# Combine weights of a mixture of experts: spread by GpSimd copies instead of by TensorE products

### What does this kernel compute?

```python
def gnn(x, adj):                                   # x: normalised
    h = (1.0 + eps) * x + einsum('bnm,bmd->bnd', adj, x)
    return relu(h @ W1 + b1) @ W2 + b2             # 128 -> 256 -> 128

def moe(tokens):                                   # tokens: normalised
    probs = softmax(tokens @ router_w.T)
    rw, re = top_k(probs, 2)
    rw = rw / rw.sum(-1, keepdims=True)
    combine = zeros((N, 8)).at[arange(N)[:, None], re].set(rw)
    out = tokens
    for e in range(8):
        h = gelu(tokens @ w1[e] + mb1[e])          # 128 -> 128
        out = out + combine[:, e:e+1] * (h @ w2[e] + mb2[e])
    return out

x = x + gnn(layernorm(x), adj)
x = x + moe(layernorm(x))
```

### What does the change do?

The weights of all four token tiles and eight experts lie side by side in one 128 x 128 tile (four copies: rounded, remainder, rounded, whole), and one transpose takes it to PSUM. ScalarE copies the rows of the whole weights to c_whole, a DMA writes those 32 rows of 128 into a single row of 4096 on one partition (c_row), and GpSimd copies each expert's 512 values to all 128 partitions (c_bc). The product on VectorE reads c_bc, in SBUF, where it read bankC. The bias of the way down becomes four products, one for each token tile. The arithmetic of the weights goes from VectorE to GpSimd, and z is made by two instructions over the whole group where there were four. g_sb holds all eight experts; the transposes of adj get the two PSUM banks that bankC had. The ways down of a group are all taken in the next iteration, and the output one iteration later still; each engine's order is new.

```diff
-        g_sb = sb("g_sb", [P, DEPTH, TOK])
+        c_whole = sb("c_whole", [P, P])
+        c_row = sb("c_row", [1, E * TOK])
+        c_bc = sb("c_bc", [P, E, TOK])
+        g_sb = sb("g_sb", [P, E, TOK])
...
+            def flatten(i):
+                sp.wait_ge(c_whole_ready, i.count(1, 1))
+                after(sp, cb_ready, i.count(E, 0))
+                sp.dma_start(c_row[0:1, :], c_whole[WHOLE * PART:(WHOLE + 1) * PART, :]).then_inc(c_flat, 16)
...
+            def gap_first(n):
+                pool.wait_ge(top_ready, n.count(1, 1))
+                nc.gpsimd.tensor_tensor(gap[:], top[:, :, 0], top[:, :, 1], ALU.subtract).then_inc(gap_ready, 1)
+                pool.wait_ge(first_ready, n.count(1, 1))
+                step(n, 1, nc.gpsimd.tensor_tensor(tilt[:], first_e[:], wide(half[:]), ALU.add))
+            def combine_weights(n):
+                pool.wait_ge(th_ready, n.count(1, 1))
+                step(n, 2, nc.gpsimd.tensor_tensor(tilt[:], tilt[:], wide(th[:]), ALU.mult))
+                step(n, 3, nc.gpsimd.tensor_tensor(tilt[:], tilt[:], wide(plus[:]), ALU.add))
+                pool.wait_ge(chosen_ready, n.count(1, 1))
+                after(pool, cT_ps, n.count(1, 0))
+                step(n, 4, nc.gpsimd.tensor_tensor(c_parts[:, WHOLE].rearrange("p e t -> p t e"), tilt[:], chosen[:],
+                                                   ALU.mult))
...
+            def broadcast(i, experts):
+                if 0 in experts:
+                    pool.wait_ge(c_flat, i.count(16, 16))
+                after(pool, gc_ready, i.count(E, max(experts) + 1 - E))
+                after(pool, cb_ready, i.count(E, min(experts)))
+                nc.gpsimd.tensor_tensor(pool_cell[:], half[:, 0:2], half[:, 2:4], ALU.add)
+                for e in experts:
+                    nc.gpsimd.partition_broadcast(c_bc[:, e, :], c_row[0:1, e * TOK:(e + 1) * TOK]).then_inc(cb_ready, 1)
...
             def iteration(i):
+                b, n, f = i.at(-1), i.at(1), i.at(2)
+                broadcast(b, range(3, 7))
+                if not opened(n, 2):
+                    add_bias(n)
+                gap_first(i)
+                broadcast(b, range(7, 8))
+                combine_weights(i)
+                residual(i)
+                ln1_rstd(f)
+                add_self(nc.gpsimd, pool, f)
+                ln2_rstd(n)
+                broadcast(i, range(3))
...
+            def z_centre(n):
+                nc.vector.tensor_tensor(z[:], x1[:], over_features(mv2[:, :, 0]), ALU.subtract).then_inc(z_centred, 1)
+            def z_scale(n):
+                nc.vector.tensor_tensor(z[:], z[:], over_features(rs2[:]), ALU.mult).then_inc(z_ready, 1)
...
             def weigh(i, e):
                 dve.wait_ge(g_ready, i.count(E, e + 1))
-                dve.wait_ge(cb_ps, i.count(E, e + 1))
+                dve.wait_ge(cb_ready, i.count(E, e + 1))
                 after(dve, lo_ready, i.count(E, e + 1 - DEPTH))
-                nc.vector.tensor_tensor(gc[:, e % DEPTH, :], g_sb[:, e % DEPTH, :], bankC[e % 2][:],
+                nc.vector.tensor_tensor(gc[:, e % DEPTH, :], g_sb[:, e, :], c_bc[:, e, :],
                                         ALU.mult).then_inc(gc_ready, 1)
...
-                for t in range(T):
-                    last = nc.tensor.transpose(bankO[:, t * P:(t + 1) * P], c_parts[:, t, :], ident[:])
-                last.then_inc(cT_ps, 1)
+                nc.tensor.transpose(bankO[:, 0:P], c_parts[:].rearrange("p r e t -> p (r e t)"),
+                                    ident[:]).then_inc(cT_ps, 1)
-            def spread(i, e):
-                pe.wait_ge(cT_ready, i.count(1, 1))
-                after(pe, gc_ready, i.count(E, e))
-                for q in range(2):
-                    mm(bankC[q][:], sel[:, e + q, :], cT[:], True, True).then_inc(cb_ps, 1)
...
-                    mm(bankY[:], mb2[:], cT[:], True, False)
+            def bias(i):
+                pe.wait_ge(cT_ready, i.count(1, 1))
+                for t in range(T):
+                    mm(bankY[:, t * P:(t + 1) * P], mb2[:, t, :], cT[:], False, False)
```

More of the change, by code:

```diff
@@ L69, in gnn_moe_block @@
     DEPTH = 4
-    ROW_TILE = 32
-    CR = 2 * ROW_TILE
+    PARTS = 4
+    HIGH, LOW, AGAIN, WHOLE = range(PARTS)
+    PART = E * T
+    assert PARTS * PART == P
     x_rows = x.rearrange("g (c p) d -> p (g c) d", p=P)
@@ L91, in gnn_moe_block @@
         eps1 = sb("eps1", [P, 1])
+        one = sb("one", [P, 1])
         half = sb("half", [P, T])
+        plus = sb("plus", [P, T])
         minus = sb("minus", [P, T])
@@ L167, in gnn_moe_block, with starts @@
         bankH = [psum(f"bankH{j}", [P, TOK]) for j in range(2)]
-        bankC = [psum(f"bankC{j}", [P, TOK]) for j in range(2)]
+        bankT = [psum(f"bankT{g}", [P, TOK]) for g in range(GG)]
         bankY = psum("bankY", [P, TOK])
         class LoopBanks:
-            adj, agg, hidden, result = (bankA, bankB), bankA, (bankB, bankA), bankB
+            agg, hidden, result = bankA, (bankB, bankA), bankB
         class StartBanks:
-            adj, agg, hidden, result = bankH, bankC[0], (bankC[1], bankY), bankY
+            agg, hidden, result = bankH[0], (bankH[1], bankY), bankY
+        def starts(n):
+            return n.k is None and n.c == 1
         def banks_of(n):
-            return StartBanks if n.k is None and n.c == 1 else LoopBanks
+            return StartBanks if starts(n) else LoopBanks
         small_weights = sem("small_weights")
@@ L223, in gnn_moe_block @@
         lg_ps = sem("lg_ps")
+        lg_copied = sem("lg_copied")
         lg_ready = sem("lg_ready")
+        top_ready = sem("top_ready")
+        first_ready = sem("first_ready")
+        top_cut = sem("top_cut")
+        rest_ready = sem("rest_ready")
+        chosen_ready = sem("chosen_ready")
         gap_ready = sem("gap_ready")
         th_ready = sem("th_ready")
-        top_step = sem("top_step")
+        route_step = sem("route_step")
         cT_ps = sem("cT_ps")
+        c_whole_ready = sem("c_whole_ready")
         cT_ready = sem("cT_ready")
-        cb_ps = sem("cb_ps")
+        c_flat = sem("c_flat")
+        cb_ready = sem("cb_ready")
         h_ps = sem("h_ps")
@@ L240, in gnn_moe_block, with run, opened, absent @@
         o_stored = sem("o_stored")
-        CLEARED, DIAG, CONSTS, SMALL_SETUPS, SETUPS, TOP_STEPS = 6, 8, 13, 7, 11, 9
+        CLEARED, DIAG, CONSTS, SETUPS, ROUTE_STEPS = 8, 10, 11, 7, 6
         block = ctx.enter_context(nc.Block())
[L246 to L261, removed]
+        def run(eng, iteration):
+            for c in range(4):
+                iteration(Step(None, c))
+            with eng.Fori(0, (GROUPS - 6) // 2) as k:
+                iteration(Step(k, 4))
+                iteration(Step(k, 5))
+            for c in range(GROUPS - 2, GROUPS + 2):
+                iteration(Step(None, c))
+        def opened(s, groups):
+            return s.k is None and s.c < groups
+        def absent(s):
+            return s.k is None and not 0 <= s.c < GROUPS
         def after(eng, what, count):
@@ L305, in _ @@
             sp.wait_ge(pool_const, CLEARED)
-            for row in (0, E, ROW_TILE, ROW_TILE + E):
-                sp.dma_start(mb2_sb[row:row + E, :], mb2_rows).then_inc(b2_rows, 16)
+            for part in (HIGH, LOW, AGAIN):
+                for t in range(T):
+                    sp.dma_start(mb2_sb[part * PART + t:(part + 1) * PART:T, t, :], mb2_rows).then_inc(b2_rows, 16)
             def iteration(i):
+                a, f = i.at(-2), i.at(2)
                 if i.k is not None:
@@ L313, in iteration @@
                     sp.lower_val(i.count(GG, GG))
[L314 to L319, removed]
+                    sp.lower_val(i.count(1, -1))
+                    sp.lower_val(i.count(E, 0))
+                if not absent(f):
+                    x_view, adj_view = rows(f, x_rows), rows(f, adj_rows)
+                if not absent(a):
+                    out_view = rows(a, out_rows)
+                if not absent(f):
                     sp.wait_ge(xb_ready, i.count(1, 1))
@@ L324, in iteration @@
                     sp.wait_ge(adjT_ps, i.count(GG, GG))
[L325 to L331, removed]
+                    load(f, x_view, adj_view)
+                if not absent(a):
+                    store(a, out_view)
+                if not absent(i):
+                    flatten(i)
+            run(sp, iteration)
             sp.wait_ge(o_stored, 16 * GROUPS)
@@ new lines, in combine_weights @@
+            def combine_weights(n):
+                if absent(n):
+                    return
+                pool.wait_ge(th_ready, n.count(1, 1))
[5 more added lines that the diff above has]
+                                                   ALU.mult))
+                whole = c_parts[:, WHOLE].rearrange("p e t -> p (e t)")
+                both = c_parts[:, HIGH:AGAIN + 1:2].rearrange("p r e t -> p r (e t)")
```

(203 more changed lines are left out.)

407 lines of the change are left out of this document (126 added, 281 removed).

### Where does the old version spend its time?

The page is one execution under the profiler, slowest core; times in us unless marked ns, Lnnn a source line. Parts: engine busy times, 40 slices in busy tenths (PEclk is TensorE's granted clock), DMA queues, the critical chain, the costliest instruction groups (busy, mean ns, idle before and its releaser), DMA issues.

```text
span 382.9 us, 7130 instructions
## 1 busy us (share of the span) xinstructions
PE 354.1 (92%) x1843; PEld 288.8 (75%) x1843; DVE 331.5 (87%) x1078; ACT 253.3 (66%) x460; POOL 124.9 (33%) x175
## 2 busy tenths in 40 slices
PE   0577799999999999999999999999999999999895
PEld 0465588888787878878787878878788887878674
DVE  1777978989999898989989898999989899997984
ACT  1233686777768676785868677786867678586663
POOL 5517401606143250705225160613425070431100
PEclk9989999999999999999999999999999999999998
DMA  6422000302103030300203030110303030000001
GB/s 183 128 83 84 0 1 3 110 2 64 47 2 110 0 110 0 107 2 27 82 0 110 0 110 0 47 63 0 110 0 110 0 100 10 24 3 2 27 1 57
DMA packets 28242, 18.35 MB, mean 48 GB/s; under 512 B 1042, under 2 KB 28228, under 8 KB 28228
## 3 DMA queue, kind: packets, MB, share of 16 engines
q1 hardware_dynamic: 27904, 17.98, 15.2%
q10 hardware_dynamic: 324, 0.21, 0.3%
HBM read 13.99 MB, written 4.19 MB: 47 GB/s over the span
## 4 chain that ended last, share of the span: by engine, by line
PE 55%; DVE 26%; issue 8%; ACT 4%; POOL 3%; DMA 2%; DVEq 1%; SPq 0%; POOLq 0%; ACTq 0%
PE bankY L894 13%; PE bankH L894 12%; PE bankB L894 10%; PE bankA L894 10%; PE bankC L894 4%; DVE gc L741 4%; DVE z L670 3%; DVE gc_lo L747 3%; DVE gap L706 3%; PE bankO L967 2%; POOL rs L364 2%; DMA adj_sb<-in_adj 2%; ACT adjT L434 2%; DVE st L656 2%; DVE st L619 2%
## 5 line engine op out<-in xcount | busy, mean ns | idle before, releaser
L483 ACT ACTIVATE g_sb<-bankH,mb1T 128x512 f32<-128x512 f32 x128 | 85.3, 682 | 37.8 <-PE bankH L894 36.3
L747 DVE TENSOR_TENSOR gc_lo<-gc,gc_hi 128x512 fp32r<-128x512 f32 x128 | 89.7, 711 | 7.6 <-ACT gc_hi L491 7.3
L491 ACT ACTIVATE gc_hi<-gc 128x512 fp32r<-128x512 f32 x128 | 80.5, 631 | 18.8 <-DVE gc L741 15.0
L741 DVE TENSOR_TENSOR gc<-g_sb,bankC 128x512 f32<-128x512 f32 x128 | 86.4, 681 | 5.1 <-DVE chosen L718 2.6
L362 POOL TENSOR_TENSOR ve<-mv,ln_eps 128x4 f32<-128x4 f32 x16 | 3.2, 202 | 187.5 <-DVE mv L661 187.5
L894 PE MATMUL bankY<-gc_hi,w_lo 128*128 128x512 f32 x128 | 53.2, 416 | 1.2 <-DVE gc_lo L747 1.2
L894 PE MATMUL bankH<-zT_hi,w_lo 128*128 128x512 f32 x128 | 53.1, 415 | 0.0
L894 PE MATMUL bankY<-gc_lo,w_hi 128*128 128x512 f32 x128 | 50.8, 397 | 0.0
L894 PE MATMUL bankY<-gc_hi,w_hi 128*128 128x512 f32 x128 | 50.7, 396 | 0.0
L894 PE MATMUL bankH<-zT_lo,w_hi 128*128 128x512 f32 x128 | 50.7, 396 | 0.0
L894 PE MATMUL bankH<-zT_hi,w_hi 128*128 128x512 f32 x128 | 50.4, 394 | 0.0
(11 more groups left out here) (137 smaller groups left out, 649.4 us busy)
## 6 DMA issues: line engine op xcount, KB each, us to landing
adj_sb<-in_adj SPq DMA_DIRECT2D x16, 512.0 KB, 4.0
x_sb<-in_x SPq DMA_DIRECT2D x16, 256.0 KB, 3.0
out<-o_sb SPq DMA_DIRECT2D x16, 256.0 KB, 2.3
w_sb<-in_L_ffn_w SPq DMA_DIRECT2D x2, 512.0 KB, 8.2
W_sb<-in_L_gnn_W ACTq DMA_DIRECT2D x1, 128.0 KB, 5.5
W_sb<-in_L_gnn_W SPq DMA_DIRECT2D x1, 128.0 KB, 10.3
b_bc<-in_L_gnn_b ACTq DMA_DIRECT2D x1, 64.0 KB, 6.5
mb_sb<-in_L_ffn_b SPq DMA_DIRECT2D x4, 4.0 KB
```

The lines of the kernel that those rows point to most:

```text
L483: nc.scalar.activation(g_sb[:, e % DEPTH, :], bankH[e % 2][:], ACT.Gelu, bias=mb1T[:, e:e + 1]).then_inc(g_ready, 1)
L491: nc.scalar.activation(gc_hi[:, e % DEPTH, :], gc[:, e % DEPTH, :], ACT.Copy).then_inc(hi_ready, 1)
L741: nc.vector.tensor_tensor(gc[:, e % DEPTH, :], g_sb[:, e % DEPTH, :], bankC[e % 2][:], ALU.mult).then_inc(gc_ready, 1)
L747: nc.vector.tensor_tensor(gc_lo[:, e % DEPTH, :], gc[:, e % DEPTH, :], gc_hi[:, e % DEPTH, :].bitcast(F32), ALU.subtract).then_inc(lo_read ...
```

### How long did it take before?

| | before |
|---|---|
| median of three runs | 383.42 us (382.93 to 384.63) |
| profiled execution | 384.65 us, span 382.9 us |
| TensorE busy | 354.1 us, 92% of the span |
| VectorE busy | 331.5 us, 87% |
| ScalarE busy | 253.3 us, 66% |
| GpSimd busy | 124.9 us, 33% |
| chain of waits | TensorE 55%, VectorE 26%, issue 8%, ScalarE 4%, GpSimd 3% |

### Did it help?

Run time went up by 144.2%.

The changed kernel took 937.33 us (median of four runs, 935.21 to 938.68) against 383.89 us before (four runs, 382.93 to 384.63): a ratio of 2.4415, 95% interval 2.4334 to 2.4496. It is slower by 553 us. Its profiled execution took 938.68 us, with a span of 936.9 us.

The account below looks back on a forecast made before the run. TensorE set the pace at 21.9 us a group, VectorE close behind; floors alone gave near 335 us. Waits would hold VectorE at 20 or 21 us, gaining 1.2 us on some fourteen groups: 366 us, range 345 to 410.

Parts of the forecast that it names:

- the price of GpSimd's new work: GpSimd's combine weights and eight copies: single-input work at least 0.52 us each, with room beside some 9 us of other work.
- What was said of TensorE: TensorE loses spreading products and weight transposes, 3.2 us a group, regains about 0.1 us in bias products, then needs 18.8 us.
- the floor: Time by the engine floors alone, TensorE 18.8 and VectorE about 17.8 us a group: near 335 us, not expected to be reached.
- VectorE and GpSimd hold each other up: A VectorE instruction with both operands in SBUF waits for GpSimd and the reverse; the eight products now read SBUF twice.
- The waits: VectorE waiting for GpSimd over SBUF operands: back to 20 or 21 us a group, leaving a gain of 1.2 us.
- The way to a slower time that was named: Copies also shut out VectorE: 11, 9 and 4.2 us exclude each other, 24.2 us a group, about 420 us; slower 0.38.

### Why was the prediction wrong?

The prediction was 366 us, in a range of 345 to 410, most likely faster; the kernel took 937.3 us.

**The main cause is a price that the sum did not have at all: a change of kind on GpSimd.** In the changed kernel GpSimd goes three times a group from ordinary instructions to a block of copies of a row to all partitions and back. In one group of the steady part each way in has 5.8 to 6.0 us of idle time in the trace and each way back 7.0 to 7.5 us (over all 48 blocks 5.7 to 6.3 and 6.6 to 7.8 us), so a block costs some 13 us besides its copies, and three blocks 39.4 us of a group's 56.6 us. Over the span the gaps sum to 619 us, and each has a pair of MODIFY_POOL_CONFIG instructions at its head. With ordinary GpSimd copies in the same places and under the same waits, the kernel took 388.2 us, without these gaps. With the eight row copies in one block instead of three it took 578.2 us. With three unused row copies a group, each behind a 0.2 us addition, put into the kernel before, that kernel went from 384.4 to 746.7 us.

**The step that failed** was the price of GpSimd's new work: eight copies at the 0.52 us of a fill of the same size, beside some 9 us of other work, so that GpSimd "has room". What lies between a row copy and its neighbours was put at nothing, without a reason, and measured 39.4 us a group. The copy itself took 0.80 to 0.91 us, which would have done little; the error was to price a kind of instruction that the old trace did not contain from rows of other kinds, and to look at its length alone. The Trainium skill, GPSIMD Engine Reference, section 2.1 Instruction dispatch, says that the first call to a freshly loaded kernel on GpSimd pays a load of about 6 us that no instruction in the profile shows. By that, the trace agrees on the way in (5.7 to 6.3 us, in no busy row). The page speaks of a first call; here it came with each block. It gives no price for the way back to ordinary instructions, which was the longer one here.

**What was said of TensorE held in kind, and for the most part in size.** Taking out eight spreading products and three of four transposes was to bring TensorE, which set the pace, from 21.9 to 18.8 us a group. With a one-element fill in place of each copy, and fixed numbers for the combine weights, TensorE was busy for 19.5 of a group's 19.6 us and the kernel took 348.4 us, 35.6 us less than before. So the relief is real: 2.3 us a group where 3.1 were forecast, and 348 us where the floor was put at 335. Where the other 0.8 us went is not shown.

**That VectorE and GpSimd hold each other up was foreseen, but under-priced.** It was read from a VectorE instruction with its operands in SBUF that ended just when an addition of GpSimd's did, while the product that read PSUM, from 203.44 us on, took its 0.68 us in the midst of another:

```profile
202.91 1.77 POOL L370 TENSOR_TENSOR res<-x,z 128x512 f32<-128x512 f32 x1
```

The waits were to bring VectorE to 20 or 21 us a group and the time to 366 us. With ordinary copies VectorE was indeed busy for 20.8 us, but GpSimd, which the sum had at some 13 us with its copies, rose to 21.2 us, the group took 22.0 us and the kernel 388.2 us. Two terms were too small: an ordinary copy took 1.01 us, not 0.52, and GpSimd's other work took 12.6 us, not 9, even with one-element fills in place of the copies. VectorE's product lasted 0.86 us and its remainder 0.85 us beside ordinary copies, against 0.68 and 0.71 us before; with the fills they took 0.80 and 0.70 us. That these instructions are longer because the two engines shut each other out is the reading that fits; no run isolates it. In all, the ordinary copies and what they do to the rest cost 39.8 us. So even without the changes of kind the design, with ordinary copies of about 1 us, would have given the TensorE gain away, at 1.012 times the time before. Ordinary copies read all partitions and the row copies one, so this is not exactly what row copies without gaps would cost.

**The way to a slower time that was named** was that the copies and VectorE's work exclude each other, at 24.2 us a group and 420 us. It had the right sign for the wrong reason: ordinary copies with all that they hold up cost about 40 us, the changes of kind 549 us (937.3 less 388.2).

**What stays open:** what the chip does inside a gap, and why the way back is longer. Each gap begins with the pair of MODIFY_POOL_CONFIG instructions, and besides a few register, branch, semaphore and drain instructions nothing else of GpSimd's is recorded in it. The DMA queues do not show a transfer for each: the two that are marked as carrying instructions have 7 and 13 packets in the changed kernel, 7 and 12 with ordinary copies.

### What carries over to other kernels?

Before an engine gets a kind of instruction that its trace does not yet hold, measure one of it among its neighbours, in place, and read the idle time on both sides as well as its length: on GpSimd a row copy took under 1 us, and the two changes around each block of them cost some 13 us. If such instructions must be used, gather them: the price went by blocks, not by copies. Pairs of MODIFY_POOL_CONFIG in the trace, beyond the one at the start, are the sign of such a change. And work moved from TensorE to GpSimd is not free on VectorE, when both read operands in SBUF: VectorE's remainder took 0.85 us beside ordinary copies on GpSimd and 0.70 us without them. Count the two engines together.

### What did the runs show of the hardware that was not expected?

- The gaps around a block of row copies did not depend on its length: 5.87 us ahead of a block of eight, 5.88 us ahead of a block of one, 6.7 to 7.8 us behind either. They came at every block again, not only at the first. In the chain of waits they appear as "issue", no engine's busy time holds them, and a pair of MODIFY_POOL_CONFIG of 0.13 us or less stands at the head of each.
- The pair alone is not what costs: every kernel has one at its start, 1.1 us in. The idle time of GpSimd there was 0.2 or 0.3 us in the three kernels without row copies, and 9.1 to 10.2 us in the three with them. The first two lines are of the kernel before, the third is of the changed kernel.

```profile
L374 POOLq MODIFY_POOL_CONFIG  x2: 11/11/11, 1.1 to 1.1; - x2
1.19 0.29 POOL L374 TENSOR_SCALAR_AFFINE_SELECT ident<-ident 128x128 f32<-128x128 f32 x1 [0.24 <-POOL ident L373]
...
10.03 0.28 POOL L465 TENSOR_SCALAR_AFFINE_SELECT ident<-ident 128x128 f32<-128x128 f32 x1 [9.10 <-issue]
```

- A row copy of 512 elements to 128 partitions took 0.80 us alone with VectorE idle, and as much in a block of four (3.20 us, VectorE busy for 2.31 us of it), but 1.00 us in the block of eight beside a busier VectorE (8.02 us, VectorE busy for 7.05 us). Busy time by stretch, columns as in the stretches above; the last line is of the kernel with one block:

```profile
424.42:425.22 0.80, 0.80 (x7) 0.80 (x6) 0.00 (x0) 0.00 (x0) 0.80 (x1) 0.70 0.00 0
405.68:408.88 3.20, 0.05 (x1) 0.08 (x1) 2.31 (x4) 0.00 (x0) 3.20 (x4) 0.84 0.00 0
...
324.05:332.07 8.02, 4.37 (x14) 3.87 (x15) 7.05 (x14) 3.78 (x7) 8.02 (x8) 0.63 0.00 0
```

- GpSimd's small instructions stretched when VectorE was full: the multiplication that makes c_parts, 32 elements a row, took 0.94 us on average from 100 to 320 us in the kernel with ordinary copies and 0.56 us in the one with fills in their place, against 0.26 us in the changed kernel, where VectorE had pauses. The group by line of that stretch, of the kernels with ordinary copies and with fills (busy us, mean ns, idle us before):

```profile
L441 POOL TENSOR_TENSOR c_parts<-tilt,chosen 128x32 f32<-128x32 f32 x10 | 9.4, 942 | 1.2 <-POOL tilt L437 0.8
...
L442 POOL TENSOR_TENSOR c_parts<-tilt,chosen 128x32 f32<-128x32 f32 x11 | 6.2, 563 | 1.3 <-POOL tilt L438 0.8
```
